# B and C rows of a selective scan from 32 weight columns, in four groups of 32 PSUM partitions

**Profile.** How to read it: one execution, slowest core, us unless ns; L and a number is a source line. 1 busy time by engine, 2 the same in 40 slices (tenths; PEclk the granted TensorE clock), 3 DMA queues, 4 the chain that set the end, 5 groups by cost and what they waited for, 6 DMA issues and landing times.

```text
span 1426.5 us, 23438 instructions
## 1 busy us (share of the span) xinstructions
PE 1358.4 (95%) x8598; PEld 1075.7 (75%) x8628; DVE 1012.5 (71%) x1358; ACT 880.9 (62%) x1459; POOL 904.1 (63%) x578
## 2 busy tenths in 40 slices
PE   8899999999999999989899999999999999999988
PEld 4444559999999988956677777777777678678777
DVE  7755543322332353488998999999989989989897
ACT  4211121111111133489999989999999999999983
POOL 4222211222222211369999999999999999999995
PEclk9999999999999999999999999999999999999999
DMA  9921126766776756232332533524433523523542
GB/s 298 400 94 59 59 82 234 267 245 247 268 255 245 267 198 222 93 87 75 96 91 67 128 94 88 131 64 119 105 95 91 130 71 91 133 75 94 129 96 68
DMA packets 57762, 205.18 MB, mean 144 GB/s; under 512 B 6575, under 2 KB 32815, under 8 KB 48822
## 3 DMA queue, kind: packets, MB, share of 16 engines
q1 hardware_dynamic: 42358, 146.55, 29.4%
q0 software_dynamic: 15296, 57.19, 17.5%
HBM read 141.78 MB, written 31.00 MB: 121 GB/s over the span
## 4 chain that ended last, share of the span: by engine, by line
PE 60%; POOL 23%; DVE 7%; issue 6%; ACT 2%; DMA 2%; POOLq 0%; DVEq 0%; ACTq 0%
POOL hst L731 18%; PE bank L1654 17%; PE bank L1599 9%; PE bank L1667 8%; PE bank L1821 5%; PE bank L1708 3%; PE bank L1841 3%; DVE hst L1497 2%; PE bank L1738 2%; POOL xpad L674 2%; PE bank L1700 2%; POOL dbuT L695 2%; PE bank L1719 2%; PE bank L1829 2%; PE bank L1629 2%
## 5 line engine op out<-in xcount | busy, mean ns | idle before, releaser
L1497 DVE TENSOR_TENSOR_SCAN hst<-dA,carry,bank 128x512 f32<-128x512 f32 x512 | 631.6, 1269 | 61.8 <-PE bank L1821 39.8
L731 POOL TENSOR_TENSOR hst<-hst,c_bc 128x2048 f32<-128x2048 f32 x127 | 582.3, 4614 | 17.1 <-POOL carry L726 3.0
L938 ACT ACTIVATE dA<-delta,negA 128x512 f32<-128x512 f32 x512 | 354.1, 713 | 9.1 <-DVE hst L1497 8.8
L1821 PEld LDWEIGHTS bank<-ident,dbuT 128*128 128x128 f32 x2048 | 241.6, 141 | 146.5 <-issue 65.6
L1821 PE MATMUL bank<-ident,dbuT 128*128 128x128 f32 x2048 | 310.6, 276 | 33.3 <-DVE hst L1497 29.4
L927 ACT ACTIVATE dbuT<-duT,bT 128x512 f32<-128x512 f32 x382 | 269.3, 712 | 7.0 <-PE bank L1821 7.0
L1654 PEld LDWEIGHTS bank<-f_sb,w_gu 128*128 128x128 f32 x2240 | 256.1, 192 | 5.3 <-issue 2.9
L1654 PE MATMUL bank<-f_sb,w_gu 128*128 128x128 f32 x2240 | 256.9, 275 | 0.7 <-ACT f_sb L795 0.7
L1841 PE MATMUL bank<-ident,hst 128*128 128x128 f32 x1520 | 209.5, 274 | 3.8 <-POOL hst L731 2.9
L659 POOL TENSOR_TENSOR x_sb<-x_sb,neg_half 128x1 f32<-128x1 f32 x35 | 22.7, 648 | 274.5 <-DVE x_sb L1281 274.5
L1841 PEld LDWEIGHTS bank<-ident,hst 128*128 128x128 f32 x1520 | 174.9, 142 | 6.0 <-POOL hst L731 4.1
(11 more groups left out here) (218 smaller groups left out, 1703.9 us busy)
## 6 DMA issues: line engine op xcount, KB each, us to landing
w_gu<-in_w_gu SPq DMA_DIRECT2D x35, 2048.0 KB, 7.4
c_bc<-c_rows SPq DMA_DIRECT2D x64, 512.0 KB, 4.2
hst<-hst POOLq DMA_DIRECT2D x31, 1024.0 KB, 9.1
sorted_x<-sg_a SPq DMA_DIRECT2D x12, 387.0 KB, 12.0
x_sb<-sorted_x SPq DMA_DIRECT2D x35, 129.0 KB, 7.2
x_sb<-in_x SPq DMA_DIRECT2D x8, 512.0 KB, 7.2
w_d<-in_w_d SPq DMA_DIRECT2D x1, 4096.0 KB, 20.3
x_mix<-x_sb SPq DMA_DIRECT2D x1, 4096.0 KB, 30.8
```

Source lines behind the costliest of these rows:

```text
L731: pool.tensor_tensor(h[:], h[:], c, ALU.mult).then_inc(hc_ready, 1)
L938: act.activation(dA[:, at % DA_BUFS, :], delta[q % B][:, d, :], ACT.Exp, scale=negA[:, d, n:n + 1]).then_inc(dA_ready, 1)
L1497: v.tensor_tensor_scan(h[:, d, :], dA[:, at % DA_BUFS, :], bank[4 + u % 2][:], carry1[q % B][:, n, d:d + 1], ALU.mult, ALU.add).then_inc(s ...
L1821: ins = pe.transpose(bank[4 + u % 2][:, i * P:(i + 1) * P], dbuT[(DS * q + n) % DBU_BUFS][:, i, d * P:(d + 1) * P], ident[:])
```

**Timings so far.**

- Time, median of 3 runs: 1426.78 us (1424.15 to 1427.94)
- Profiled execution: 1428.33 us, span 1426.5 us
- Granted TensorE clock: 0.996
- 900 to 1000 us, busy of 100 us: PE 95.63, PEld 75.00, DVE 92.70, ACT 93.58, POOL 94.96

**Task.**

```python
x_dbl = jnp.einsum('bdl,ed->ble', xc, W_x)            # 160 columns: 128 dt, 16 B, 16 C
dt, Bm, Cm = jnp.split(x_dbl, [DT_RANK, DT_RANK + D_STATE], axis=-1)
dt = jnp.einsum('blr,dr->bdl', dt, W_dt)
delta = jax.nn.softplus(dt + b_dt[None, :, None])
A = -jnp.exp(A_log)

def step(state, inp):
    d_t, b_t, c_t, u_t = inp
    dA = jnp.exp(d_t[..., None] * A)
    state = dA * state + (d_t * u_t)[..., None] * b_t[:, None, :]
    y_t = jnp.einsum('bdn,bn->bd', state, c_t)
    return (state, y_t)
...
y = ys.transpose(1, 2, 0) + D[None, :, None] * xc
y = y * jax.nn.silu(z)
out = jnp.einsum('bdl,ed->ble', y, W_out) + b_out
```

**Change tried.** The product takes only the 32 columns of W_x for B and C. The chunk's four tiles go to four groups of 32 PSUM partitions of the same bank, so it takes 16 matmuls of 128 columns in place of four of 512, and all stand in slot 32. Each group holds 16 B rows and 16 C rows. The copy and the turn are of 128 columns, and the C rows are stored with four DMAs, one for each group. The dt product keeps its form under another name.

```diff
@@ -64,7 +64,7 @@
 PE_G = (12, 14, 15, 16)
 PE_DT = (22, 23, 24, 26)
 PE_DL = (28, 34, 36, 41)
-PE_BC = (30, 31, 32, 34)
+PE_BC = 32
 PE_BT = 48
 PE_DUT = (51, 53, 54, 55)
 PE_Z = (9, 10, 10, 11, 11, 12, 13, 14)
@@ -139,7 +139,7 @@
                 ADDED[q - back, n, d] = len(ADDED) + 1
 WHOLE = [max(at for (chunk, n, d), at in ADDED.items() if chunk == q) for q in range(CHUNKS)]
 
-CLAIMED = {"DT": PE_DT[0], "BC": PE_BC[0], "BT": PE_BT}
+CLAIMED = {"DT": PE_DT[0], "BC": PE_BC, "BT": PE_BT}
 for h in range(2):
     CLAIMED[f"G{h}"], CLAIMED[f"OUT{h}"], CLAIMED[f"XN{h}"] = PE_G[2 * h], PE_OUT[TPC * h], PE_XN[h]
 for d in range(DB):
@@ -540,11 +540,13 @@
 
             def store_c(c):
                 wait_freed(sp, c - 1, "BC")
-                sp.dma_start(c_rows[c:c + 1, :, :], bc_rows[P - DS:P, :]).then_inc(c_stored, 16)
+                for i in range(TPC):
+                    rows = bc_rows[i * 2 * DS + DS:(i + 1) * 2 * DS, 0:P]
+                    sp.dma_start(c_rows[c, :, i * P:(i + 1) * P], rows).then_inc(c_stored, 16)
 
             def load_c(q, m):
 
-                sp.wait_ge(c_stored, 16 * q + 16)
+                sp.wait_ge(c_stored, 16 * TPC * (q + 1))
                 wait_past(sp, hc_ready, DS * q + 2 * m - 2)
                 slot = 2 * m % C_BUFS
                 src = c_rows[q:q + 1, 2 * m:2 * m + 2, :].broadcast_to([P, 2, CH])
@@ -584,7 +586,7 @@
                     if m == 4 and q + 1 < CHUNKS:
                         store_c(q + 1)
                     if m == 6 and q + 2 < CHUNKS:
-                        sp.wait_ge(c_stored, 16 * (q + 2))
+                        sp.wait_ge(c_stored, 16 * TPC * (q + 2))
                         load_xn(q + 2)
             sp.wait_ge(res_added, 16 * (CHUNKS - 1))
             sp.dma_start(out[:, tiles_of(CHUNKS - 2), :], g_out[(CHUNKS - 2) % B][:]).then_inc(stored, 16)
@@ -846,8 +848,8 @@
 
             def bc(t):
                 wait_full(act, t, "BC")
-                wait_past(act, c_stored, 16 * (t + 1))
-                is_freed(act.copy(bc_rows, place(t, "BC")[:]), t, "BC")
+                wait_past(act, c_stored, 16 * TPC * (t + 1))
+                is_freed(act.copy(bc_rows[:, 0:P], place(t, "BC")[:, 0:P]), t, "BC")
 
             def turn_y(t, d):
                 wait_full(act, t, f"YF{d}")
@@ -1344,15 +1346,15 @@
 
             def bc(t):
                 wait_full(v, t, "BC")
-                wait_past(v, c_stored, 16 * (t + 1))
-                is_freed(v.tensor_copy(bc_rows, place(t, "BC")[:]), t, "BC")
+                wait_past(v, c_stored, 16 * TPC * (t + 1))
+                is_freed(v.tensor_copy(bc_rows[:, 0:P], place(t, "BC")[:, 0:P]), t, "BC")
 
             def turn_b(t):
                 wait_full(v, t, "BT")
-                rows = place(t, "BT")[:].rearrange("p (t n) -> p t n", n=P)
+                rows = place(t, "BT")[:, 0:P].rearrange("p (t n) -> p t n", n=2 * DS)
                 if t == CHUNKS - 2:
-                    v.tensor_copy(c_last[:], rows[:, :, P - 1]).then_inc(c_turned, 1)
-                is_freed(v.tensor_copy(bT[(t + 1) % B][:], rows[:, :, P - 2 * DS:P - DS]), t, "BT")
+                    v.tensor_copy(c_last[:], rows[:, :, 2 * DS - 1]).then_inc(c_turned, 1)
+                is_freed(v.tensor_copy(bT[(t + 1) % B][:], rows[:, :, 0:DS]), t, "BT")
 
             def result(t, h):
 
@@ -1729,15 +1731,24 @@
                     ins = pe.transpose(M[:, i * P:(i + 1) * P], zy[(t - 1) % B][:, i, d * P:(d + 1) * P], ident[:])
                 is_full(ins, t, f"YF{d}")
 
-            def low_rank(t, name, lo, n, d):
+            def dt_part(t, d):
                 if t < 0:
                     pe.wait_ge(xc_ready, d + 1)
                 elif d == 0:
                     pe.wait_ge(xc_ready, DB * (t + 1) + DB)
-                M = claim(t, name) if d == 0 else place(t, name)
-                ins = pe.matmul(M[0:n, :], w_x[:, d, lo:lo + n], xc[:, d, :], start=(d == 0), stop=(d == DB - 1))
+                M = claim(t, "DT") if d == 0 else place(t, "DT")
+                ins = pe.matmul(M[:], w_x[:, d, 0:DR], xc[:, d, :], start=(d == 0), stop=(d == DB - 1))
                 if d == DB - 1:
-                    is_full(ins, t, name)
+                    is_full(ins, t, "DT")
+
+            def bc(t):
+                pe.wait_ge(xc_ready, DB * (t + 1) + DB)
+                M = claim(t, "BC")
+                for d in range(DB):
+                    for i in range(TPC):
+                        ins = pe.matmul(M[i * 2 * DS:(i + 1) * 2 * DS, 0:P], w_x[:, d, DR:], xc[:, d, i * P:(i + 1) * P],
+                                        start=(d == 0), stop=(d == DB - 1))
+                is_full(ins, t, "BC")
 
             def dt(t, d):
                 if d == 0:
@@ -1748,9 +1759,7 @@
             def turn_b(t):
                 wait_freed(pe, t, "BC")
                 M = claim(t, "BT")
-                for i in range(TPC):
-                    ins = pe.transpose(M[:, i * P:(i + 1) * P], bc_rows[:, i * P:(i + 1) * P], ident[:])
-                is_full(ins, t, "BT")
+                is_full(pe.transpose(M[:, 0:P], bc_rows[:, 0:P], ident[:]), t, "BT")
 
             def turn_du(t, d):
                 if t < 0 and d == DB - 1:
@@ -1787,14 +1796,14 @@
                 if u in PE_G:
                     gate_half(q, *divmod(PE_G.index(u), 2))
                 if q + 1 < CHUNKS and u in PE_DT:
-                    low_rank(q, "DT", 0, DR, PE_DT.index(u))
+                    dt_part(q, PE_DT.index(u))
                 if q + 1 < CHUNKS and u in PE_DL:
                     dt(q, PE_DL.index(u))
                 turns = PE_YF if q + 1 < CHUNKS else LAST_PE_YF
                 if q >= 1 and u in turns:
                     turn_y(q, turns.index(u))
-                if q + 1 < CHUNKS and u in PE_BC:
-                    low_rank(q, "BC", XR - P, P, PE_BC.index(u))
+                if q + 1 < CHUNKS and u == PE_BC:
+                    bc(q)
                 outs = PE_OUT if q + 1 < CHUNKS else LAST_PE_OUT
                 if q >= 1 and u in outs:
                     out_proj(q, *divmod(outs.index(u), TPC))
@@ -1873,23 +1882,19 @@
                     turn_xn2(-1, 0)
                     turn_xn2(-1, 1)
                 if (j, k) == (29, 1):
-                    low_rank(-1, "DT", 0, DR, 0)
-                    low_rank(-1, "DT", 0, DR, 1)
+                    dt_part(-1, 0)
+                    dt_part(-1, 1)
                 if (j, k) == (29, 3):
-                    low_rank(-1, "DT", 0, DR, 2)
-                    low_rank(-1, "DT", 0, DR, 3)
+                    dt_part(-1, 2)
+                    dt_part(-1, 3)
                 if (j, k) == (31, 0):
                     dt(-1, 0)
                     dt(-1, 1)
                 if (j, k) == (31, 1):
                     dt(-1, 2)
                     dt(-1, 3)
-                if (j, k) == (31, 3):
-                    low_rank(-1, "BC", XR - P, P, 0)
-                    low_rank(-1, "BC", XR - P, P, 1)
                 if (j, k) == (32, 0):
-                    low_rank(-1, "BC", XR - P, P, 2)
-                    low_rank(-1, "BC", XR - P, P, 3)
+                    bc(-1)
                 if (j, k) == (32, 3):
                     turn_b(-1)
                 if (j, k) == (33, 1):
```

**Effect.** The kernel needs nearly the same time, 0.17% less.

The changed kernel took 1424.75 us (median of 20 runs, 1422.26 to 1426.16), the kernel before 1426.92 us on the same chips (20 runs, 1424.15 to 1429.01). The ratio is 0.9983, with an interval of 0.9977 to 0.9989: 2.4 us faster (1.6 to 3.3). The forecast was 1425.3 us, 1.5 us under the kernel before. The ratio and its interval are worked out from all runs, so they differ a little from the quotient of the two medians (2.2 us here); microseconds of a gain or a loss go by the ratio unless the text says otherwise. The profiled execution has a span of 1421.3 us and a granted clock of 0.998; it lies 5.2 us under the profiled one of before, about twice what the runs say, so the two spans are not compared as wholes.

What follows compares the result with a forecast made beforehand. The prediction took TensorE to be waited for until about 760 us in the chunk shown, then GpSimd from 766.64, and TensorE in the opening. Sum: 1426.8 - 1 (chunks) - 0.5 (opening) = 1425.3 us, range 1419 to 1432.

Steps and rivals of the forecast that it cites:

- The product's price: B and C product per chunk: 3.57 us if the four column groups run one after another, 0.9 us if they overlap fully.
- the lower bound: B and C product in a chunk: as low as 0.9 us if its four column groups overlap fully.
- the upper bound: B and C product in a chunk: 3.57 us, from 32 passes of 128x128 in the expert stage, without overlap.
- The chunks: Seven chunks, where GpSimd is mostly the one waited for: 0 to 0.3 us saved each, 1 us in all.
- the opening's term: Opening, product itself on the chain, 1.72 us for half: between 0 and 2 us saved, 0.5 us in the sum.
- The prediction's rival: Seven chunks: 3.57 us in one slot delays scans 2.7 us, GpSimd about 1 us each; 1434 us; slower over 0.3%: 0.22.

**Why the prediction was right.**

**Where the gain comes from.** Most of the 2.4 us comes from the first chunk's B and C rows, which are made once, among the last expert tiles. TensorE is busy there without a gap and is what everything waits for. Its product took 3.44 us in that place before and takes 1.01 us now, the turn 0.44 and 0.11 us, and the stretch as a whole fell from 41.32 to 38.75 us, 2.57 us. Two runs carry this. With the product of the kernel before made two times more in the opening, 6.87 us of work on the chain of waits, the kernel became 7.0 us slower (5.0 to 9.0), so time there counts about one to one. With the new form in the seven later chunks alone the time stayed that of before (ratio 1.0000, 0.9991 to 1.0009), so the chunks give 1.3 us at most. The traces say the same: from the first turned rows of the scans to the third chunk's dt rows it is 154.30 us in the kernel before, 154.27 us with the new form in the opening alone and 154.37 us with the product made two times more, so a shorter or longer opening is handed on whole that far. The most direct test is weaker: with the new form in the opening alone the kernel was only 0.9 us faster, with an interval from 2.1 us less to 0.4 us more.

**The product's price.** The prediction gave it bounds, 3.57 us if the four groups run one after another and 0.9 us if they overlap. It is 1.01 us, so they overlap, and the cost is near the lower bound. With the loops exchanged, so that eight passes in a row go to one group, the same product took 2.39 us, and the whole gain was gone (ratio 1.0003, 0.9994 to 1.0012). So the upper bound was too high: it came from passes with 128 weight columns, and those with 32 cost less even in one group. The order of the passes is worth 2.4 times and not the four times between the two bounds. The Trainium skill, TensorE: Matmul & The Clock Gate, Part 3 (Packing small matmuls), says that outputs of 32 rows at PSUM partitions 32j land in different column groups and run at the same time, and gives 2.38 times for three of them at 512 columns; here the trace agrees that they run at the same time, with 2.39 us in one order and 1.01 us in the other. That this too is 2.4 times is no second measurement of the page's figure, as it is for four groups at 128 columns.

**The chunks.** The prediction said that the product stands there off the path, where GpSimd is waited for next, and that 0 to 0.3 us a chunk would come of it, 1 us in all. The place held: behind the product the chain runs from the dt rows through delta to GpSimd's products of 4.5 us, with the new form as with the old one. The size is less sure. Five chunks took 505.2 to 505.5 us in the four kernels with the new form and overlapping groups, and 506.0 to 506.5 us in the three with the old one, about 0.2 us a chunk; with one chunk more in the stretch the two sets overlap (605.3 to 606.2 us and 606.0 to 606.5 us). The time of the kernel with the new form in the chunks alone shows no gain at all. The product and the turn take 2.43 + 0.33 us less of TensorE in each chunk, and over nine tenths of that did not reach the chunk's period. Whether the little that did is due to them or to VectorE's copy, 0.42 us shorter, was not tried.

**The step that was mis-sized.** It is the opening's term. The prediction read it as "between 0 and 2 us" and put 0.5 us of it into the sum. Its own row had the answer within reach: half of the product was on the chain with 1.72 us, and the other half stood there too, 574.15 us after the start, so all 3.44 us counted. At the 1.01 us that the product takes now that is 2.43 us less, and the turn's 0.33 us came on top. Of this, 0.2 us was given back by the first expert product behind it (3.77 in place of 3.57 us, in all five kernels with the 32-column product in the opening); why was not tried. So the term measured 2.57 us in the trace and not 0.5 us.

**Where the number was lucky.** With 2.57 us for the opening and the prediction's own 1 us for the chunks the sum would have been 3.6 us less, and the runs gave 2.4 us (1.6 to 3.3). The forecast of 1.5 us came within 1 us of that because one term was 2 us too low while the other found no gain in the time of the run that tested it. Which engine is waited for at each of the two places was right; the division of the gain between them was not.

**The way to the other side.** The prediction's rival was 3.57 us in one slot, with the scans held up and about 1 us lost in each chunk. With overlap the piece is 1.01 us, and spread over four slots the kernel took the same time (ratio 0.9986 beside 0.9983). With the loops exchanged the piece was 2.46 us, VectorE waited 1.37 us behind it, and a chunk became 0.3 us longer than with the change, 0.14 us longer than before. So the mechanism exists, at a smaller price than I gave it and with a shorter piece than I priced, and the change stays clear of it.

**What stays open.** The parts don't add up to the last microsecond. The traces give 2.57 us in the opening and about 1 us in the chunks; the whole change measured 2.4 us (1.6 to 3.3) and, run once more, 2.6 us (1.3 to 3.9). With the new form in the opening alone the time fell by 0.9 us, at most 2.1 us by its interval, though its trace shows 2.56 us less in the opening. A part of this is the granted clock of the runs. It lies between 0.995 and 1.000, and over the 128 runs whose clock is on record, straight lines with one slope, and a level of its own for each kernel on each chip, give about 0.5 us less for each 0.001 more. At equal clock, an estimate by this line, the new form in the opening alone gives 1.5 us (0.9 to 2.1), in the chunks alone 0.1 us (from 0.7 less to 0.5 more), and the change run once more 2.6 us. So about 1 us of the opening's 2.57 us is still not seen in that kernel's time. It is not lost before the third chunk's dt rows, as shown above. Single executions differ elsewhere by as much: the opening begins 564.08 to 566.10 us after the start, and from the last dt rows to the end they took 158.1 to 159.4 us.

**What to carry to other kernels.**

A product with few output rows costs TensorE much less if its pieces go in turn to different groups of 32 PSUM partitions; the order of the loops decides it, so put the group innermost (1.01 us against 2.39 us here). Price such a change at each place where the work stands: the same saving shortened the stretch by 2.57 us in the one place where TensorE was on the chain, and a chunk by about 0.2 us at most, where another engine was waited for next. Take every piece of such a row that stands on the chain into the sum, and not only the first.

**What the runs showed that I had not expected.**

Passes of 128 columns with 32 weight columns cost less than those with 128 even when eight in a row go to one group of 32 PSUM partitions. In the changed kernel and in the one with its loops exchanged, the instructions of that line have the same durations. For the latter they are, in ns, min/median/max:

```profile
L1749 PEld LDWEIGHTS bank<-xc,w_x x256: 106/110/110, 572.6 to 1275.1; 128*32 128x32 f32 x128
L1749 PE MATMUL bank<-xc,w_x x256: 272/273/297, 572.6 to 1275.2; 128*32 128x128 f32 x128
```

The load takes 110 ns where one of 128 columns takes 190 ns in the kernel before. 32 of these passes took 2.39 us, or 75 ns each, against 3.57 us, or 112 ns each, for 32 passes with 128 weight columns. In the kernel with exchanged loops a group is also followed by another one three times in the 32 passes, and how much of the 75 ns is due to the shorter load wasn't tried.
